# Issuing the weight loads of the Strassen stages from ScalarE instead of SyncE

### What is the reference?

```python
def reference(x, Wq, Wk, Wv, Wo, W_base, b_base, W_gate, W_thr, b_thr, A_w, B_w):
    x = x + _layernorm(_L0_attn_ref(_layernorm(x), Wq, Wk, Wv, Wo))
    x = x + _layernorm(_L0_ffn_ref(x_normed, W_base, b_base, W_gate, W_thr, b_thr, A_w, B_w))  # x_normed = _layernorm(x)
    return x
# attention: Q = x@Wq.T in 32 heads of 128, one K and one V head, rotary, sigmoid windows of 512
#            blended at steps of 256, then out @ Wo.T
# ffn: base = x@W_base.T + b_base (4096 x 4096), plus 8 gated rank-16 experts
```

### What was edited?

ScalarE waits for the product and issues the load, at the head of the same slot p; SyncE no longer does. The first step's loads (C = 0) stay on SyncE. Source, target, size and semaphore of each load are as before. On ScalarE the load stands ahead of the slot's `keep` and of its part of the normalization.

```diff
@@ sync_program
                 for p in range(7):
                     sp.wait_ge(c_pe, done(C, p))
-                    if C + 1 < NCP and p in (1, 2, 4, 5):
-                        b_load(C + 1, {1: "s22", 2: "s12", 4: "s11", 5: "s21"}[p])
                     if last and hs < 3 and p < 4:
                         a_load(hs + 1, ("11", "12", "22", "21")[p])
@@ scalar_program
+            blk = {"s22": 0, "s12": 1, "s11": 2, "s21": 3}
+
+            def b_load(C, n):
+                ac.dma_start(out=BS[BR[C][n]], in_=s_w.ap()[
+                             4 * (C % 8) + blk[n] + (32 if C >= 16 else 0)]).then_inc(b_ld[n], 16)
+
             for C in range(NCP):
                 hs, c = C // 8, C % 8
                 for p in range(7):
                     slot = 7 * c + p
+                    if C + 1 < NCP and p in (1, 2, 4, 5):
+                        ac.wait_ge(c_pe, done(C, p))
+                        b_load(C + 1, {1: "s22", 2: "s12", 4: "s11", 5: "s21"}[p])
                     if PO[p] == 5 or (hs < 2 and PO[p] in (3, 4)):
                         keep(C, p)
```

### Where does the old version spend its time?

The page is one execution under the profiler, slowest core; times in us unless marked ns, Lnnn a source line. Parts: engine busy times, 40 slices in busy tenths (PEclk is TensorE's granted clock), DMA queues, the critical chain, the costliest instruction groups (busy, mean ns, idle before and its releaser), DMA issues.

```text
span 3339.4 us, 68738 instructions; the slowest of 8 cores (3299.7 to 3339.4 us)
## 1 busy us (share of the span) xinstructions
PE 3058.7 (92%) x25136; PEld 2291.6 (69%) x25264; DVE 2210.3 (66%) x4893; ACT 1075.7 (32%) x1758; POOL 131.9 (4%) x254
## 2 busy tenths in 40 slices
PE   2999999999999999969999988998799998999990
PEld 1655555555555555548888877887788887888880
DVE  5845666666666666666455676776667765777775
ACT  2535666666666666530000012222112220000004
POOL 1000000000000000000000000000000000001100
PEclk8999999999999999988899999999899999999995
DMA  9908667667666766862333656778656769466677
GB/s 167 153 12 113 92 97 109 96 96 109 94 97 90 104 91 91 110 179 81 95 107 102 184 169 166 211 207 204 167 161 199 205 191 210 135 197 211 208 250 292
DMA packets 197320, 488.32 MB, mean 146 GB/s; under 512 B 79936, under 2 KB 148544, under 8 KB 162112
## 3 DMA queue, kind: packets, MB, share of 16 engines
q0 software_dynamic: 29664, 228.75, 39.3%
q1 hardware_dynamic: 167328, 255.16, 24.9%
HBM read 495.54 MB, written 185.60 MB: 204 GB/s over the span
## 4 chain that ended last, share of the span: by engine, by line
PE 73%; DVE 10%; DMA 8%; DVEq 3%; issue 3%; ACT 2%; SPq 0%; ACTq 0%; POOLq 0%
PE pb L672 34%; PE pb L526 27%; PE pb L614 5%; DVE stx L884 3%; PE pb L598 2%; DMA s_yn<-XREG 2%; DMA XREG<-xin 2%; DVE BIG L1065 1%; PE pb L692 1%; DMA BIG<-s_yn 1%; DMA XREG<-ss_in 1%; ACT XREG L865 1%; PE pb L592 1%; PE pb L624 1%; PE pb L594 1%
## 5 line engine op out<-in xcount | busy, mean ns | idle before, releaser
L672 PE MATMUL pb<-WREG,BIG 128*128 128x256 bf16 x9152 | 1059.2, 278 | 46.4 <-DVE WREG L1024 29.7
L526 PE MATMUL pb<-BIG,WREG 128*128 128x512 bf16 x4256 | 1089.0, 381 | 9.3 <-DMA WREG<-wq 4.3
L672 PEld LDWEIGHTS pb<-WREG,BIG 128*128 128x128 bf16 x9152 | 910.9, 100 | 170.3 <-issue 49.4
L526 PEld LDWEIGHTS pb<-BIG,WREG 128*128 128x128 bf16 x4256 | 397.2, 98 | 342.7 <-issue 11.0
L672 PE MATMUL pb<-BIG 128*128 128x256 bf16 x5120 | 586.4, 275 | 0.0
L672 PEld LDWEIGHTS pb<-BIG 128*128 128x128 bf16 x5120 | 505.6, 99 | 63.0 <-issue 0.3
L788 ACT ACTIVATE WREG<-pb 128x512 bf16<-128x512 f32 x704 | 415.3, 599 | 294.6 <-PE pb L598 186.5
L811 ACT COPY XREG<-pb 128x512 f32<-128x512 f32 x128 | 73.7, 584 | 958.1 <-PE pb L672 531.7
L614 PEld LDWEIGHTS pb<-XREG,WREG 128*128 128x128 bf16 x3072 | 220.3, 98 | 114.8 <-issue 4.6
L798 ACT COPY XREG<-pb 128x387 f32<-128x387 f32 x512 | 246.6, 482 | 152.0 <-PE pb L614 147.4
L614 PE MATMUL pb<-XREG,WREG 128*128 128x129 bf16 x3072 | 263.5, 221 | 4.1 <-ACT WREG L788 1.2
(11 more groups left out here) (141 smaller groups left out, 2590.3 us busy)
## 6 DMA issues: line engine op xcount, KB each, us to landing
WREG<-s_w SPq DMA_DIRECT2D x88, 1024.0 KB, 7.2
BIG<-s_w SPq DMA_DIRECT2D x40, 1024.0 KB, 6.6
WREG<-wq POOLq DMA_DIRECT2D x32, 1024.0 KB, 11.1
s_w<-wo POOLq DMA_DIRECT2D x32, 1024.0 KB, 26.8
s_w<-wb POOLq DMA_DIRECT2D x32, 1024.0 KB, 26.7
BIG<-xin POOLq DMA_DIRECT2D x20, 1024.0 KB, 61.1
s_at<-WREG SPq DMA_DIRECT2D x128, 128.0 KB, 10.5
s_a<-XREG SPq DMA_DIRECT2D x128, 128.0 KB, 6.6
```

Of the source, the lines that this page charges most:

```text
L526: mm = pe.matmul(bank[:], lhs[:, kt * 128:kt * 128 + 128], BT[:, x0:x0 + 4, kt * 128:kt * 128 + 128], start=(kt == 0), stop=(kt == KT - 1))
L672: mm = pe.matmul(out, a[:, k, 128 * tt:128 * tt + 128], b[:, 256 * k:256 * k + 256], start=(k == 0), stop=(k == 15 and not moe))
```

### How long did it take before?

| | |
|---|---|
| Time, median of 3 runs | 3344.41 us (3320.31 to 3452.26) |
| Profiled execution | 3340.95 us, span of its slowest core 3339.4 us |
| Spans of the eight cores | 3299.7 to 3339.4 us |
| TensorE busy | 3058.7 us, 92% of the span |
| VectorE busy | 2210.3 us, 66% |
| ScalarE busy | 1075.7 us, 32% |

### Did it help?

New time over old: 1.0213, so slower.

| | before | after |
|---|---|---|
| Time, median | 3398.34 us, 4 runs (3320.31 to 3741.99) | 3415.23 us, 4 runs (3387.11 to 3485.47) |
| Profiled execution | 3340.95 us | 3423.51 us |
| Span of the slowest core | 3339.4 us (core 6) | 3422.0 us (core 7) |
| Mean span of the eight cores | 3314.9 us | 3375.5 us |
| Hardware queues, MB | 255.16 on one | 125.12 and 130.03 on two |

The changed kernel takes 1.0213 times as long, 95% interval 1.0138 to 1.0289: slower beyond doubt, while whether by more than 2% stays open.

A forecast was written before the change was run, and what follows sets the result against it. TensorE, busy for 92% of the span where the change acts, was taken to set the time. The sum was 3341 less 8 plus 5, about 3338 us, range 3314 to 3364 us.

The forecast's parts named there:

- the price of sharing: At a row-group change, weight traffic shares engines with the transposes TensorE waits for: up to 3 to 5 us back.
- Loads leave earlier: At row-group changes, weight loads issued from ScalarE's queue leave some 10 to 20 us earlier than from SyncE's.
- the gain from it: Of VectorE's 26 us of weight waits at row-group changes, most lies off the path; TensorE gains 3 to 8 us.
- ScalarE's delays are harmless: PSUM copies come 3.5 us later and loads behind normalization a few us late; with 14 us of slack, these mostly fit.
- The way to a slower kernel that was named: Transposes hold up ScalarE's issue 20 to 30 us per row-group change, PSUM stays full: 3380 us; over 2% slower: 5%.

### Why was the prediction wrong?

The forecast was 3338 us with a range of 3314 to 3364 us and 92% for a change within 2%; the median came out at 3415.23 us, the profiled execution at 3423.51 us, and the ratio at 1.0213 (1.0138 to 1.0289).

- **Main cause.** At two places, where the row group changes, SyncE issues four 2 MB transposing loads. With the change, weight loads from ScalarE's queue are in flight beside them. On the slowest core, at the first of these places, the transposes fall from 288 GB/s to 17 GB/s and a weight load lands after 79.6 us. TensorE's wait for the transposed activations and gate weights rises from 28.2 to 94.1 us (mean of eight cores), and the mean span by 60.7 us with it. With just the 8 of 124 loads that meet the transposes put back on SyncE, the kernel took 3338.7 us (mean of two runs) against 3339.7 us before the change. Cut to a sixteenth of their bytes, in the same queue at the same moments, they left a wait of 23.0 us and a time of 3334.93 us. Held back on ScalarE until the transposes had landed, they left a wait of 18.3 us.
- **The step that failed: the price of sharing.** The prediction said that the weight traffic would share the engines with the transposes and give "3 to 5 us back at a change". The sharing was seen, and its size was off by seven to eleven times: 33 us at each of two changes. Besides, the sum took off the 5 us of one change, though transposes are loaded at two. No rate stood behind the price; it would fit transfers whose bytes simply add up. These do not: together the transfers moved 46 GB/s on the slowest core, the transposes alone 289 GB/s.
- **A sign of it stood in the trace before.** On core 6 of the kernel before, while a transpose and a software-queue transfer were both in flight, from 2328 to 2338 us, the DMA view reads:

```profile
DMA packets 2302, 0.88 MB, mean 88 GB/s; under 512 B 2269, under 2 KB 2269, under 8 KB 2269
...
q0 software_dynamic: 33, 0.28, 64.0%
q1 hardware_dynamic: 2268, 0.58, 57.5%
```

  That is 58 GB/s for the transposes, where the same core showed 183 GB/s from 2304 to 2313 us with the transpose all but alone. It was no sure sign: these are ten slow microseconds of a stretch (2313 to 2344 us) that moved 179 GB/s in all, and core 7 of the same kernel moved 211 GB/s with transposes, a weight load and the gate weights in flight. The prediction noted that TensorE waited for this data and did not ask what its rate was with a second stream beside it.
- **Loads leave earlier: right; the gain from it: not seen.** The weight loads were to leave 10 to 20 us earlier. Counted from the first transposing load, they left after 6.9, 13.9 and 28.2 us (slowest core after) instead of 9.9, 40.8 and 63.0 us (slowest core before), which is also what brought them beside the transposes. The 26 us of VectorE's waits for weight blocks were held to be mostly off the path, and 3 to 8 us were given to TensorE, 8 of them in the sum. VectorE's wait for weights fell from 24.1 to 14.5 us (mean of eight cores). TensorE's waits for what VectorE delivers in the Strassen stages did not fall: 55.1 us before, 56.7 us after.
- **ScalarE's delays are harmless: right.** A copy out of PSUM that now waits for the whole product makes VectorE wait longer (on core 0, at one line, 59.6 us against 50.6 us in the first row group), and TensorE not at all: between 1505 and 1855 us TensorE of core 0 is busy 344.26 us after and 344.61 us before.
- **The way to a slower kernel that was named: wrong in its mechanism.** It had ScalarE held up in issuing, 20 to 30 us at a time, and 3380 us. ScalarE's issues of these loads took 0.326 us at the median and 0.391 us at most on the slowest core. What stood still was the data. That the kernel became slower, as this way had it, was for another reason.

The Trainium skill, "DMA: Bandwidth & Descriptors", section "Rules for kernel authors", says that spreading DMAs over the engines does not help bandwidth, as all run on the same 16 DMA engines and interleave. The trace agrees for plain loads: at the first change of row group, where activations are loaded untransposed, core 0 moves 19.38 MB in 100 us before and 18.47 MB after. The same section says "A transpose next to ordinary DMAs needs nothing", in a row on keeping transposes of different queues in order. For the time the measurement here decides otherwise: 17 GB/s beside them at worst against 288 GB/s alone.

What stays open is where in the DMA path the two streams block each other, and why the first weight load passed beside the transposes at 291 GB/s in all while a later one crawled. What is shown is that the loss needs the weight loads' bytes, from ScalarE's queue, beside the transposes: put in the transposes' own queue, cut in size or held back, they left the wait for the transposed data and the gate weights at 30.2, 23.0 and 18.3 us, against 28.2 us before the change.

### What carries over to other kernels?

Before a transfer is moved to another queue, look up what it will be in flight beside: its old queue may have been what kept it apart. A transposing load is the neighbour to look for, and its rate in the trace with and without a second stream gives a first idea of the price; the same streams here moved anything from 46 to 291 GB/s. If it must be apart, a plain load can stand in the transposes' own queue, as before the change; holding it back by a semaphore until they have landed freed the transposes as well, but VectorE then waited some 34 us for the weights and the kernel took 1.0112 times as long as before the change.

### What did the hardware show that was not expected?

- A transposing load beside a plain load of another hardware queue can make both crawl: 17 and 14 GB/s (1.18 and 1.00 MB in 70 us), with the gate weights of the software queue in flight too, where the transpose alone ran at 288 GB/s. With the gate weights cut to a thirty-second, the two still moved no more than 75 GB/s together over 20 us on one core. It does not always happen: for 7 us the changed kernel moved 291 GB/s with both in flight. Two plain streams from the same two queues did not: 2 MB activation loads beside weight loads landed in 22.6 us at the median instead of 16.3 us (core 0), and the stretch moved 18.47 MB in 100 us instead of 19.38 MB.
- The loss is not the sum of its parts. With the weight loads held back the mean wait was 18.3 us; with the gate weights at full size and the weight loads cut to a sixteenth it was 23.0 us, with the weight loads at full size and the gate weights cut to a thirty-second 50.0 us, with both at full size 94.1 us. The gate weights so add 44.1 us where the weight loads are at full size, and without these the whole wait is 23.0 us.
- The loss scatters widely between cores that do the same work: 67.6 to 142.6 us in one execution, against 21.1 to 38.7 us before. The slowest core sets the time, so the scatter costs as well: the mean span grew by 60.7 us and the slowest by 82.6 us.
